# Moving the low halves of the expert and router weights from GpSimd to VectorE

### What is the reference?

```
x = x + matmul(fake_quant(layernorm(x)), fake_quant(ctx))      # x: 2 x 128 x 2048, ctx: 2 x 2048 x 2048
x = x + attention(layernorm(x))                                 # 32 heads of 64; qkv 2048 x 6144, out 2048 x 2048
n = layernorm(x)
probs, ids = top_k(softmax(n @ W_router.T), 2)                  # 8 experts
h = einsum(n, A) * combine(probs / sum(probs), ids)             # rank 16 for each expert
x = x + n @ W_base.T + b_base + 2 * einsum(h, B)
```

### What was edited?

The loop over the three extra pieces leaves GpSimd's program and enters VectorE's, after the last low half of the transposes; between two extra pieces VectorE splits a weight piece (2, then 3). The waits and semaphores are the same ones.

```
             # gpsimd
-            for n in range(EXTRAS):
-                pool.wait_ge(extra_hi_ready, n + 1)
-                high, low, source = extra_parts(n)
-                pool.tensor_tensor(low, source, high.bitcast(fp32), ALU.subtract).then_inc(extra_ready, 1)
-
             pool.wait_ge(ctx_used, CTX_PIECES)
...
             # vector
             xT_low(2)
             split(1)
             xT_low(3)
+            for n in range(EXTRAS):
+                dve.wait_ge(extra_hi_ready, n + 1)
+                high, low, source = extra_parts(n)
+                dve.tensor_tensor(low, source, high.bitcast(fp32), ALU.subtract).then_inc(extra_ready, 1)
+                if n < EXTRAS - 1:
+                    split(2 + n)
...
-            for i in range(2, len(ORDER)):
+            for i in range(1 + EXTRAS, len(ORDER)):
                 if i in HURRY and i != first_b:
                     split_first_half(i)
                 split(i)
```

### Where does the old version spend its time?

The page is one execution under the profiler, slowest core; times in us unless marked ns, Lnnn a source line. Parts: engine busy times, 40 slices in busy tenths (PEclk is TensorE's granted clock), DMA queues, the critical chain, the costliest instruction groups (busy, mean ns, idle before and its releaser), DMA issues.

```text
span 309.4 us, 2906 instructions; the slowest of 8 cores (303.1 to 309.4 us)
## 1 busy us (share of the span) xinstructions
PE 249.4 (81%) x1070; PEld 173.5 (56%) x1070; DVE 222.2 (72%) x200; ACT 205.8 (67%) x210; POOL 21.9 (7%) x35
## 2 busy tenths in 40 slices
PE   0008997627978999889998899979999998796994
PEld 0004442216856877668675588847855554454873
DVE  3242553489966968869679696877977888579894
ACT  2455742248668597784977859767787668478771
POOL 8300000075000000000000000000000000000030
PEclk9999999975999999999999999999999999976899
DMA  7999999999999999999999999999999999998401
GB/s 215 294 336 329 344 327 323 305 314 340 328 339 336 341 346 332 335 327 344 332 338 307 342 336 338 327 348 333 336 345 338 337 293 344 316 351 303 174 14 34
DMA packets 14646, 95.45 MB, mean 309 GB/s; under 512 B 1816, under 2 KB 1832, under 8 KB 4136
## 3 DMA queue, kind: packets, MB, share of 16 engines
q1 hardware_dynamic: 14416, 95.23, 92.8%
q10 hardware_dynamic: 152, 0.02, 0.0%
q0 software_dynamic: 64, 0.01, 0.0%
HBM read 95.00 MB, written 0.26 MB: 308 GB/s over the span
## 4 chain that ended last, share of the span: by engine, by line
DMA 47%; PE 29%; DVE 11%; ACT 10%; issue 1%; SPq 1%; ACTq 0%
DMA raw<-ow_pieces 18%; DMA raw<-qkv_pieces 17%; DMA raw<-ctx_pieces 12%; PE ps L887 9%; DVE w L645 7%; ACT w L367 6%; PE ps L920 6%; PE ps L894 5%; PE ps L839 2%; DVE xn L590 2%; PE ps L845 2%; ACT ctx_space L348 1%; PE ps L1043 1%; PE ps L854 1%; PE ps L902 1%
## 5 line engine op out<-in xcount | busy, mean ns | idle before, releaser
L645 DVE TENSOR_TENSOR w<-raw,w 128x2048 fp32r<-128x2048 f32 (+1 forms) x72 | 158.1, 2203 | 36.9 <-ACT w L367 36.3
L367 ACT ACTIVATE w<-raw 128x2048 fp32r<-128x2048 f32 (+1 forms) x72 | 132.2, 1842 | 41.0 <-DMA raw<-qkv_pieces 25.3
L887 PE MATMUL ps<-w,xT 128*128 128x512 f32 x256 | 67.3, 405 | 0.6 <-ACT w L367 0.6
L920 PE MATMUL ps<-w,xT 128*128 128x512 f32 x192 | 50.5, 404 | 10.2 <-DVE w L645 9.6
L887 PEld LDWEIGHTS ps<-w,xT 128*128 128x128 f32 x256 | 49.3, 198 | 11.0 <-ACT w L367 1.5
L920 PEld LDWEIGHTS ps<-w,xT 128*128 128x128 f32 x192 | 34.0, 188 | 22.8 <-DVE w L645 14.3
L894 PE MATMUL ps<-w,xT 128*128 128x512 f32 x128 | 36.0, 402 | 0.6 <-DVE w L645 0.4
L348 ACT ACTIVATE ctx_space<-raw,quant,inv_s 128x2048 uint8<-128x2048 f32 x8 | 16.8, 2096 | 25.4 <-DMA raw<-ctx_pieces 21.7
L920 PE MATMUL ps<-w,att 128*128 128x512 f32 x96 | 27.0, 421 | 5.2 <-DVE w L645 2.7
L894 PEld LDWEIGHTS ps<-w,xT 128*128 128x128 f32 x128 | 24.0, 194 | 8.6 <-DVE w L645 4.5
L920 PEld LDWEIGHTS ps<-w,att 128*128 128x128 f32 x96 | 17.8, 196 | 15.1 <-issue 5.7
(11 more groups left out here) (134 smaller groups left out, 214.8 us busy)
## 6 DMA issues: line engine op xcount, KB each, us to landing
raw<-qkv_pieces SPq DMA_DIRECT2D x48, 1024.0 KB, 17.8
raw<-ctx_pieces SPq DMA_DIRECT2D x15, 1024.0 KB, 17.9
raw<-ow_pieces SPq DMA_DIRECT2D x12, 1024.0 KB, 17.8
raw<-base_pieces SPq DMA_DIRECT2D x6, 1024.0 KB, 21.6
raw<-ow_pieces SPq DMA_DIRECT2D x8, 512.0 KB, 19.0
raw<-base_pieces SPq DMA_DIRECT2D x4, 512.0 KB, 15.8
raw<-aw_pieces SPq DMA_DIRECT2D x2, 544.0 KB, 18.4
x<-x_in SPq DMA_DIRECT2D x1, 1024.0 KB, 5.5
```

The costliest lines, as they stand in the source:

```text
L367: act.activation(w[:, i % SLOTS, 0, part], raw[:, slot, part], ACT.Copy).then_inc(w_hi_ready, 1)
L645: dve.tensor_tensor(w[:, i % SLOTS, 1, part], raw[:, slot, part], w[:, i % SLOTS, 0, part].bitcast(fp32), ALU.subtract).then_inc(w_ready, 1)
L887: pe.matmul(rows, lhs(j * KP + k, part), w[:, slot, 0, columns(k)], start=opens and j == 0 and k == 0 and part == 0, stop=False)
L920: ins = pe.matmul(ps[:, BANK[s, c], :], lhs(j * KP + k), w[:, i % SLOTS, part, columns(k)], start=opens and k == 0, stop=closes and k == K ...
```

### How long did it take before?

| | |
|---|---|
| time, median of 3 runs | 307.73 us (307.52 to 309.46) |
| the profiled execution: its slowest core's span | 309.4 us (cores: 303.1 to 309.4 us) |
| TensorE busy | 249.4 us (81%) |
| VectorE busy | 222.2 us (72%) |
| ScalarE busy | 205.8 us (67%) |
| GpSimd busy | 21.9 us (7%) |
| HBM read | 95.00 MB, mean 308 GB/s |
| chain that ended last | DMA 47%, PE 29%, DVE 11%, ACT 10% |

### Did it help?

Change in run time: +1.6%.

| | before | after |
|---|---|---|
| time, median (4 runs each) | 308.60 us (307.52 to 309.82) | 313.47 us (313.19 to 315.82) |
| ratio | 1 | 1.0164, 95% interval 1.0128 to 1.0200 |
| slowest core's span in the profiled execution | 309.4 us | 311.6 us (cores: 302.5 to 311.6 us) |
| VectorE busy | 222.2 us | 220.3 us |
| GpSimd busy | 21.9 us | 14.5 us |

The change costs 4.9 us by the medians, more than the range allowed. In the run of 315.82 us cores 4 to 7 had a lower granted clock (0.83 to 0.92) than cores 0 to 3 (0.98), and the ratio leaves that run out.

A forecast was written before the change was run, and what follows sets the result against it. The prediction took the DMA queue to bound the kernel: 2.7 us lost on the first late load and some 0.2 us on the next two, the faster norm adding no gain, gave 307.7 + 2.9 = 310.6 us, range 308.4 to 312.8 us.

The forecast's parts named there:

- the range: Whole kernel: predicted time after the change between 308.4 and 312.8 us, around 310.6 us.
- The main cause: Ring slots of the three extra pieces: VectorE frees them later, so loads of weight pieces five to seven are issued late.
- Faster norm, small gain: Normalise steps without GpSimd's subtractions beside them: some 4.6 us off the norm, little of it reaching the end.
- The sum: Whole kernel: 307.7 + 2.9 = 310.6 us, the late loads' cost added to the time before.
- The other side: End of kernel: lost transfer time won back, TensorE's earlier start of some 2.5 us reaches the end: 305.2 us; no separate chance.
- Order and issue times: VectorE's subtractions among weight splits: first done near 79.6 us, next two loads issued near 83.2 and 86.8 us.
- the price of an empty queue: First late load: issued near 79.6 us, 5.5 us alone, fifth piece landing near 85.1 instead of 82.4 us: 2.7 us lost.
- A second term: Next two late loads, issued near 83.2 and 86.8 us: each just late, some 0.2 us more.
- Nothing wins it back: After the late loads: DMA stays full, so the 2.9 us lost are not recovered by the end.

### Why the prediction had the cause right and its size too small

**The main cause.** The change made the kernel 4.9 us slower (313.47 against 308.60 us, ratio 1.0164) because three weight loads are issued late. Weight pieces 4, 5 and 6 (counted from 0) go into the slots of the ring of load buffers that held the expert and router weights, and those slots are free only when the low halves of these weights (each value minus its rounded high half) are made: at 66, 69 and 71 us by GpSimd, at 78.2, 81.6 and 85.0 us by VectorE, behind its own work on the first weight pieces. The one queue that loads them, which bounds the kernel, moved nothing from 77 to 80 us on the slowest core. Holding up just these three loads in the kernel before, with all work left where it was, cost 5.1 us (310.82 against 305.75 us, ratio 1.0175); leaving the subtractions on VectorE but putting them right behind the normalise steps brought the time back to that of the kernel before (305.94 against 305.75 us, ratio 1.0004).

**Faster norm, small gain: the mechanism held.** The prediction took some 4.6 us off the norm; the four normalise steps went from 6.39 to 1.92 us, 4.5 us off. In the trace before, two of them took 2.60 and 2.96 us beside GpSimd's two-input subtractions, and the second ended 0.5 us after the last subtraction; the other two, after that, took under 0.9 us together. The Trainium skill, in "SBUF — State Buffer", section "Who interferes with whom", describes an exclusive lock on ports that VectorE and GpSimd share, under which the later instruction waits out the whole of the other; the trace agrees with its 2.60 and 2.96 us against 0.48 us for a step alone. That little of this reaches the end was right: with the subtractions left out altogether and no load late, the kernel took 1.2 us less than before (307.47 against 308.67 us; 0.8 us less in the mean over the cores). The sum had put this gain at nothing, which made the miss smaller than the error in the cost. The other side that the prediction named, 2.5 us off through an earlier start of TensorE, did not come about.

**Order and issue times: right within 2 us.** The first subtraction was put near 79.6 us and ended at 78.2 on the slowest core, the others near 83.2 and 86.8 us and ended at 81.6 and 85.0.

**The step that failed: the price of an empty queue.** The prediction let the queue run full until the fourth piece's landing near 79.5 us, added 5.5 us for a load alone, and so lost 2.7 us. The 5.5 us held: the late first load took 4.7 to 6.0 us from issue to use on the eight cores. What failed is the moment from which the loss was counted, for that landing time was read from a queue with more loads behind it. With none behind it, the fourth piece landed at 77.4 us on the slowest core, and the transfers had thinned before: DMA shares of 0.77, 0.69, 0.31 and 0.06 in the four microseconds from 73 us, then nothing until 80. In 72 to 80 us the cores lost 8 x 0.535 = 4.3 us on average, not 2.7. In the kernel before, holding all three loads only until two weight pieces were split, about when the change issues the first of them, lost 8 x 0.60 = 4.8 us of transfer time there and cost 4.2 us at the end (309.93 against 305.75 us).

**A second term too small.** The next two late loads were put at 0.2 us together. In 80 to 90 us the cores lost 10 x 0.14 = 1.4 us of transfer time: each of these loads went into a nearly empty queue, which on core 6 moved nothing again from 82.0 to 82.8 us, and on the slowest core their pieces landed 4.0 and 4.3 us apart instead of about 3.1 (1.05 MB at 336 GB/s). At the end they were worth about 1 us: in the kernel before, giving the three loads three late moments instead of the first for all took 0.9 us longer by the medians (310.82 against 309.93 us; those times overlap) and 1.3 us longer in the mean over the cores (no overlap).

**Nothing wins it back: right in the main.** Some 5.7 us of transfer time were lost; from 100 us on the queue was full in both traces (shares of 0.98 to 1.01 until 270 us). Less the faster norm's 1.2 us that is 4.5 us, and the measured ratio stands for 4.0 to 6.2 us. The share doesn't show everything: at a share of 1.00 the cores moved 310 GB/s on average in 90 to 100 us against 339 before, and 339.2 against 336.5 GB/s from 100 to 240 us. That is some 0.9 us lost and 1.1 us won back, which nearly cancel; why the rates differ is not shown.

**What was not the cause.** VectorE's 3.7 us of added work cost nothing where it stood early. TensorE's granted clock was 0.81 to 0.83 on the slowest core from 100 to 240 us, but a core at 1.00 in the same execution took 311.1 us against 311.6, and the run with the early subtractions had means of 0.90 to 0.93 on all cores and lost nothing.

### What carries over to other kernels?

Before moving a step between engines, ask whose buffer its end frees: here three subtractions (7.5 us on GpSimd, 3.7 us on VectorE) were the gate of 3 MB of loads, and their place in the new engine's order, not their cost, set the time. Price a gap in a saturated queue from when it begins to thin, not from when its last load is seen to land, and let each load that is issued into an empty queue pay again. If such a step must go to a busy engine, put it ahead of work that waits for later loads.

### What did the runs show of the hardware?

- The DMA share falls before the last load has landed. On the slowest core it was below 0.8 from 73 us, and the fourth piece was taken up at 77.42 us; the same piece was taken up at 79.47 us in the kernel before on that core, with loads queued behind it.
- A 1 MB load into an empty queue took 4.7 to 6.0 us from its issue to ScalarE's copy on the eight cores after the change (5.95 us on the slowest core, from 78.25 to 84.20 us), against about 3.1 us per piece in a full queue. The first packet moved 0.8 to 2.1 us after the issue began, and ScalarE's copy began 0.3 to 0.5 us after the last packet on the five cores where the queue then stood still (1, 3, 5, 6 and 7). The Trainium skill, in "DMA: Bandwidth & Descriptors", section "Anatomy of one DMA — SWDGE (gpsimd) path", gives a fixed 2.0 us per transfer for loads issued by GpSimd and puts most of it at completion; these loads are issued by SP, and here more lay ahead of the first packet than behind the last.
